# Issuing the plain transfers of an attention block from SyncE's queue instead of ScalarE's

**Profile.** The page is one execution under the profiler, slowest core; times in us unless marked ns, Lnnn a source line. Parts: engine busy times, 40 slices in busy tenths (PEclk is TensorE's granted clock), DMA queues, the critical chain, the costliest instruction groups (busy, mean ns, idle before and its releaser), DMA issues.

```text
span 3514.6 us, 77366 instructions
## 1 busy us (share of the span) xinstructions
PE 3054.9 (87%) x26216; PEld 1945.4 (55%) x26216; DVE 3247.8 (92%) x4049; ACT 2292.2 (65%) x3453; POOL 1832.5 (52%) x1543
## 2 busy tenths in 40 slices
PE   4879889888988899989888899898889888888986
PEld 3546555555555556555565555556555465555653
DVE  7999999989998999989999899998999989999984
ACT  4666666766666676666766667666666666666663
POOL 3454654646455464554746546464554646546442
PEclk9999999999999999999999999999999999999999
DMA  2899999999999999999999999999999999999997
GB/s 78 168 168 183 189 188 196 190 183 192 187 193 189 185 196 183 185 179 194 198 189 190 186 195 193 189 193 175 191 189 195 195 178 187 186 198 191 173 202 153
DMA packets 2190348, 648.05 MB, mean 184 GB/s; under 512 B 2138432, under 2 KB 2138432, under 8 KB 2189888
## 3 DMA queue, kind: packets, MB, share of 16 engines
q1 hardware_dynamic: 2138048, 548.02, 89.1%
q10 hardware_dynamic: 51840, 94.39, 9.2%
HBM read 71.84 MB, written 33.55 MB: 30 GB/s over the span
## 4 chain that ended last, share of the span: by engine, by line
DVE 41%; issue 35%; PE 10%; DMA 7%; ACT 3%; SPq 3%; ACTq 1%; DVEq 1%; POOL 0%; POOLq 0%
DVE ps L485 26%; DMA pt<-ps 7%; DVE small L472 6%; PE mix L866 4%; PE scores L882 3%; SPq L581 3%; PE acc L896 2%; DVE on_lo L492 2%; DVE part L479 2%; DVE xstat L377 2%; ACT prob L718 1%; ACT ps L724 1%; DVE rcp L481 1%; PE mix L854 1%; ACT fl L711 0%
## 5 line engine op out<-in xcount | busy, mean ns | idle before, releaser
L718 ACT ACTIVATE prob<-scores,small 128x1024 f32<-128x1024 f32 x1024 | 1140.1, 1113 | 890.6 <-DVE ps L485 808.5
L485 DVE SCALAR_TENSOR_TENSOR ps<-prob,rcp,ps 128x1024 f16<-128x1024 f32 x1024 | 1686.9, 1666 | 16.9 <-POOL ps L659 8.4
L659 POOL TENSOR_SCALAR ps<-prob,rcp 128x1024 f16<-128x1024 f32 x512 | 578.2, 1129 | 1553.6 <-DVE rcp L481 1094.9
L472 DVE TENSOR_REDUCE small<-scores 128x1 f32<-128x1024 f32 x1024 | 1204.8, 1218 | 91.4 <-PE scores L882 90.3
L896 PE MATMUL acc<-pt,v_hi 128*64 128x256 f16 x8192 | 750.3, 284 | 211.8 <-DMA pt<-ps 203.5
L724 ACT ACTIVATE ps<-prob,rcp 128x1024 f16<-128x1024 f32 x512 | 586.7, 1146 | 202.3 <-DVE rcp L481 156.1
L896 PEld LDWEIGHTS acc<-pt,v_hi 128*64 128x64 f16 x8192 | 451.3, 113 | 407.1 <-issue 393.4
L896 PE MATMUL acc<-pt,v_lo 128*64 128x256 f16 x4096 | 603.9, 282 | 0.0
L882 PE MATMUL scores<-k_hi,q_hi 64*128 64x512 f32 x2048 | 466.3, 452 | 140.5 <-ACT prob L718 135.2
L711 ACT ACTIVATE fl<-mix,bias,inv 128x512 f32<-128x512 f32 x505 | 388.6, 769 | 65.4 <-PE mix L866 61.8
L882 PE MATMUL scores<-k_hi,q_lo 64*128 64x512 f32 x2048 | 411.8, 398 | 0.0
(11 more groups left out here) (108 smaller groups left out, 3244.1 us busy)
## 6 DMA issues: line engine op xcount, KB each, us to landing
xs<-in_x ACTq DMA_DIRECT2D x120, 256.0 KB, 3.2
hs<-in_x ACTq DMA_DIRECT2D x120, 256.0 KB, 3.5
out<-hs ACTq DMA_DIRECT2D x120, 256.0 KB, 4.5
pt<-ps SPq DMA_TRANSPOSE x1024, 5.3
pt<-in_L_conv_qkv_w SPq DMA_DIRECT2D x12, 256.0 KB, 2.6
xs<-in_x SPq DMA_DIRECT2D x8, 256.0 KB, 5.1
hs<-in_x SPq DMA_DIRECT2D x8, 256.0 KB, 2.7
out<-hs SPq DMA_DIRECT2D x8, 256.0 KB, 2.1
```

The costliest lines, as they stand in the source:

```text
L472: dve.tensor_reduce(nmax[:, k % 4:k % 4 + 1], scores[:, k % RING, :], AX.X, ALU.max, negate=True).then_inc(s_max, 1)
L485: dve.scalar_tensor_tensor(out=ps[:, k % 4, 1, :], in0=prob[:, prob_slot(k), :], scalar=rcp[:, k % 4:k % 4 + 1], in1=ps[:, k % 4, 0, :], o ...
L659: pool.tensor_scalar(ps[:, k % 4, 0, :], prob[:, prob_slot(k), :], rcp[:, k % 4:k % 4 + 1], 1.0, ALU.mult, ALU.mult).then_inc(s_ph_odd, 1)
L718: act.activation(prob[:, prob_slot(k), :], scores[:, k % RING, :], ACT.Exp, bias=nmax[:, k % 4:k % 4 + 1], scale=1.0, accum_out=sums[:, k ...
```

**Starting point.**

| what | value |
|---|---|
| time, median of 3 runs | 3523.83 us (3516.77 to 3526.85) |
| the profiled execution | 3516.77 us, span 3514.6 us, granted clock 0.973 |
| VectorE (DVE) busy | 3247.8 us, 92% of the span |
| TensorE (PE) busy | 3054.9 us, 87% |
| ScalarE (ACT) busy | 2292.2 us, 65% |
| GpSimd (POOL) busy | 1832.5 us, 52% |
| HBM read, written | 71.84 MB, 33.55 MB |
| moved by DMA in all | 648.05 MB, mean 184 GB/s |

**Task.**

```python
xn = group_norm(x, gn_gamma, gn_beta)                 # 32 groups, eps 1e-5
qkv = jnp.einsum('oc,bchw->bohw', qkv_w, xn) + qkv_b[None, :, None, None]
q, k, v = jnp.split(qkv, 3, axis=1)                   # each to (b, 8, 64, 1024)
attn = jnp.einsum('bhdt,bhds->bhts', q, k) * (1.0 / np.sqrt(64))
attn = jax.nn.softmax(attn, axis=-1)
h = jnp.einsum('bhts,bhds->bhdt', attn, v).reshape(b, c, h, w)
h = jnp.einsum('oc,bchw->bohw', proj_w, h) + proj_b[None, :, None, None]
return x + h
```

**Modification.** Inside the loop over batches every plain transfer moves from the instruction stream of ScalarE into that of SyncE, with its waits. In step p they stand between the transposes of tiles 2p and 2p + 1. What is transferred, in which step and after which semaphore counts stays the same. Code at the start and the end of the kernel, which SyncE issued already, is only rewritten for the new helpers.

```diff
-        def load_x(engine, b, part):
-            c, h = divmod(part, 2)
-            hold(engine)
-            engine.dma_start(xs[:, c, h * HALF:(h + 1) * HALF],
-                             xv[b, :, c, h * HALF:(h + 1) * HALF]).then_inc(s_x_in[part], 16)
...
         @block.sync
         def _(sp):
+            def load_x(b, part):
+                c, h = divmod(part, 2)
+                hold(sp)
+                sp.dma_start(xs[:, c, h * HALF:(h + 1) * HALF],
+                             xv[b, :, c, h * HALF:(h + 1) * HALF]).then_inc(s_x_in[part], 16)
...
+            def load_residual(b, r8):
+                hold(sp)
+                sp.dma_start(buf(r8), chunk_view(xv, b, r8)).then_inc(s_res[r8 % HS], 16)
+
+            def store(b, r8):
+                hold(sp)
+                sp.dma_start(chunk_view(ov, b, r8), buf(r8)).then_inc(s_out[r8 % HS], 16)
...
                 for k in range(0, STEPS, 2):
                     p = k // 2
                     transposes(b, k)
+                    if not last and p < 2 * CB:
+                        if p == 0:
+                            sp.wait_ge(s_xlo, CB * (b + 1))
+                            hold(sp)
+                        load_x(b + 1, p)
+                    if not first:
+                        if p == 9:
+                            for r in range(HS):
+                                load_residual(b - 1, r)
+                        if p >= 2 and slot(b, p - 2)[0] == PROJ and slot(b, p - 2)[2] + HS < 8:
+                            what = slot(b, p - 2)[2]
+                            sp.wait_ge(s_out[what % HS], 16 * hs_count(b - 1, what))
+                            load_residual(b - 1, what + HS)
+                        if p >= 1 and slot(b, p - 1)[0] == PROJ:
+                            sp.wait_ge(s_split, number(b, p - 1) + 1)
+                            store(b - 1, slot(b, p - 1)[2])
+                        if p == 27:
+                            for r in range(HS):
+                                sp.wait_ge(s_out[r], 16 * HS_USES[r] * b)
+                                hold(sp)
                     transposes(b, k + 1)
...
@@ scalar, in the loop over the steps
-                    if not last and p < 2 * CB:
-                        if p == 0:
-                            act.wait_ge(s_xlo, CB * (b + 1))
-                            hold(act)
-                        load_x(act, b + 1, p)
-                    if not first:
-                        if p == 9:
-                            for r in range(HS):
-                                load_residual(act, b - 1, r)
-                        if p >= 2 and slot(b, p - 2)[0] == PROJ and slot(b, p - 2)[2] + HS < 8:
-                            what = slot(b, p - 2)[2]
-                            act.wait_ge(s_out[what % HS], 16 * hs_count(b - 1, what))
-                            load_residual(act, b - 1, what + HS)
-                        if p >= 1 and slot(b, p - 1)[0] == PROJ:
-                            act.wait_ge(s_split, number(b, p - 1) + 1)
-                            store(act, b - 1, slot(b, p - 1)[2])
-                        if p == 27:
-                            for r in range(HS):
-                                act.wait_ge(s_out[r], 16 * HS_USES[r] * b)
-                                hold(act)
```

More of the change, by code:

```diff
@@ L536, in _, with chunk_view, buf @@
                 out_low(UNITS * (B - 1) + u, parity(B - 1), u)
-        def load_x(engine, b, part):
-            c, h = divmod(part, 2)
-            hold(engine)
-            engine.dma_start(xs[:, c, h * HALF:(h + 1) * HALF],
-                             xv[b, :, c, h * HALF:(h + 1) * HALF]).then_inc(s_x_in[part], 16)
[L545 to L555, removed]
         @block.sync
         def _(sp):
+            def load_x(b, part):
[3 more added lines that the diff above has]
+                             xv[b, :, c, h * HALF:(h + 1) * HALF]).then_inc(s_x_in[part], 16)
+            def chunk_view(dram, b, r8):
+                ot, h = r8 % 4, r8 // 4
+                return dram[b, :, ot, h * HALF:(h + 1) * HALF]
+            def buf(r8):
+                return hs[:, r8 % HS, :]
+            def load_residual(b, r8):
[4 more added lines that the diff above has]
+                sp.dma_start(chunk_view(ov, b, r8), buf(r8)).then_inc(s_out[r8 % HS], 16)
             sp.dma_start(gamma_row, gamma.rearrange("(o c) -> o c", o=1).broadcast_to([P, C])).then_inc(s_par_in, 16)
@@ L565, in _ @@
                     for i in range(2 * CB):
-                        load_x(sp, 0, i)
+                        load_x(0, i)
                 if n >= WRING:
@@ L597, in _ @@
                     for i in range(HS):
-                        load_residual(sp, B - 1, i)
+                        load_residual(B - 1, i)
                 sp.wait_ge(s_split, NCH * (B - 1) + 24 + r + 1)
-                store(sp, B - 1, r)
+                store(B - 1, r)
                 if r + HS < 8:
                     sp.wait_ge(s_out[r % HS], 16 * hs_count(B - 1, r))
-                    load_residual(sp, B - 1, r + HS)
+                    load_residual(B - 1, r + HS)
             for r in range(HS):
```

**Effect.** Run time went up by 0.86%.

The kernel after the change took 3549.28 us (median of 6 runs, 3542.61 to 3558.27), the one before 3519.36 us beside it (6 runs): a ratio of 1.0086, 95% interval 1.0073 to 1.0100, so 30 us slower. The profiled execution took 3548.81 us, span 3546.7 us, granted clock 0.967.

What follows compares the result with a forecast made beforehand. It took VectorE (92% busy) and the DMA engines (queues 89.1% and 9.2%) as close to full. About 60 us of delay, 40 exposed, less about 10 returned, gave plus 30 us: 3554 us, between 3508 and 3635.

Steps and rivals of the forecast that it cites:

- The latency of the transposes matters, and ScalarE has room: Batch loop: GpSimd stood 282.3 us and TensorE 203.5 us before transposes landed, while ScalarE was 65% busy.
- Most issues run beside ScalarE's arithmetic: On ScalarE: moving most issues away frees nothing; only step 9's three residual loads hold it up.
- One more issue of about 0.4 us mostly fits between two transposes of a step: On SyncE: two transposes take 4.8 us of a step of about 6.7 us, leaving room for a copy's issue.
- Step 9, with three residual loads in a row, delays the transpose behind them by 2.5 us: Step 9 on SyncE: three loads take 2.33 us and more behind a full queue; counted as 2.5 us per batch.
- In five projection steps SyncE waits for a store to land, perhaps 1 us: Projection steps on SyncE: the next residual load waits for a store, perhaps 1 us in five steps.
- ScalarE gives back 10 of 18 us: Step 9 on ScalarE: a 1.21 us wait goes in each of 15 batches, at most 18 us, about 10 really returning.
- The sum: Whole batch loop: about 60 us of delay, two thirds exposed as 40 us, less about 10 us: plus 30 us.
- The strongest way to the other side: Single queue: transposes land sooner, TensorE's waits shrink a tenth, ScalarE's 18 us count fully: 3495 us; chance of faster 0.18.

**Why the prediction was right on the time and wrong on where it goes.**

The main cause of the 30 us: the 360 plain transfers stand in the stream of SyncE that issues the transposes, and the transposes of the odd tiles, on which TensorE and GpSimd wait, go out and land later. In the chain of work that ended last SyncE's issuing takes 17% of the span, for 3% before. A tile is ready when VectorE has written the last of it; times are means over the odd tiles, in us:

| kernel | ratio to the time before (95%) | ready to issue | ready to landing |
|---|---|---|---|
| before | 1 | 0.77 | 6.26 |
| all transfers issued by SyncE | 1.0086 (1.0073 to 1.0100) | 1.74 | 6.89 |
| only the loads of x | 1.0028 (1.0015 to 1.0041) | 1.29 | 6.63 |
| only residual loads and stores | 1.0078 (1.0052 to 1.0104) | 1.28 | 6.64 |
| only SyncE's waits, issues on ScalarE | 0.9993 (0.9980 to 1.0006) | 0.88 | 6.40 |
| all, each cut to a sixteenth of its bytes | 0.9898 (0.9873 to 0.9923) | 1.41 | 6.24 |

For the even tiles the landing comes no later (5.63 us before, 5.47 after). The last row shows that a late issue need not cost: there the transposes land as early as before. Halved transfers, twice as many issues, cost 5.1% from SyncE and 3.9% from ScalarE, so they don't show by themselves that SyncE is the dearer place.

The delay reaches VectorE in two ways. With all transfers moved its waits for scores grow by 35 us, its idle time by 24 us and its busy time by 8 us. With the loads of x alone these waits don't grow at all (90.0 us for 90.3); there VectorE is busy 15.5 us longer, as two of its instructions fall more often beside GpSimd's work, which the late transposes have put off. That the overlap is the reason is read from the trace and wasn't tested by a run.

- **"The latency of the transposes matters, and ScalarE has room": the first half right, the second too simple.** GpSimd's waits for transposes rose from 282.3 to 573.1 us. VectorE hardly waits for GpSimd's writes (8.4 us before, 6.1 after), so little of it reaches VectorE as a wait. TensorE's waits rose from 203.5 to 264.4 us. But ScalarE's 65% wasn't free room: 24 small loads a batch, added to the 24 real transfers that it issued already, made the kernel 2.7% slower, with 150.1 us in which ScalarE stood behind its issues.
- **"Most issues run beside ScalarE's arithmetic": right.** The x loads take 365 ns there at the median. Two that were looked at stand under an exponential of 1.1 us that started before.

```profile
L542 ACTq DMA_DIRECT2D xs<-in_x x120: 339/365/432, 96.9 to 3110.4; - x120
```

- **"One more issue of about 0.4 us mostly fits between two transposes of a step": this term was mis-sized.** I took the duration of an issue on ScalarE. On SyncE, behind transposes, the same load takes 770 ns at the median, and about 0.25 us passes on either side of it. In the steps with such a load 1.31 us lie between the two transposes (median), for 0.25 us before the change. So a copy takes about 1 us, not 0.4, of a step that two transposes fill to 4.8 of 6.7 us:

```profile
L544 SPq DMA_DIRECT2D xs<-in_x x128: 355/770/1242, 6.2 to 3143.1; - x128
```

  The first nine of a batch's 32 steps, eight of them with one x load, grew by 0.80 us, about 12 us in all; with these loads moved alone the kernel took 10 us more. I had counted them as nothing.
- **"Step 9, with three residual loads in a row, delays the transpose behind them by 2.5 us": wrong for the whole change.** The three loads took 1.94 us on SyncE, and the four tile pairs around them were no longer than before (0.00 us per batch). With residual loads and stores moved alone they were 0.52 us longer. That SyncE's delay and ScalarE's gain cancel there is a guess.
- **"In five projection steps SyncE waits for a store to land, perhaps 1 us": wrong in its mechanism.** With the waits alone moved to SyncE the kernel took 0.9993 of the time before. The steps with the output projection did grow, by 1.90 us per batch in tile pairs 13 to 25, where SyncE issues stores and residual loads in nine steps, six of them in a row.
- **"ScalarE gives back 10 of 18 us": the size of the wait was right, the path not shown.** Its 15 waits of about 1.2 us behind the three loads of step 9 are gone, 17.5 us in all. Tile pairs 11 and 12 were 0.47 us per batch shorter, 7 us, but with residual loads and stores moved alone, which frees ScalarE in the same way, they were 0.46 us longer.
- **The sum came out near by luck.** Over 15 batches it had nothing for the x loads, 37.5 us of delay for step 9 and 30 us for the projection steps; the stages measured about 12, 0 and 28 us, less 5 us in the last steps. It also holds slips: 15 x (2.5 + 5 x 0.4) is 67.5 us and not about 60. Two thirds of it less the 10 us that come back are 35 us and not 30. And transfers stand in 18 steps of a batch, not 22.
- **The strongest way to the other side, that on one queue a transpose lands sooner and TensorE waits less, was partly there.** A transpose does land sooner after its issue, 4.8 us at the median for 5.3. But for the odd tiles it is issued 1 us later, and TensorE's waits grew where they would have had to shrink. Its own figures, 18 us and a tenth of TensorE's 203.5 us, give 3486 us and not 3495.

The Trainium skill, "DMA: Bandwidth & Descriptors", section "Issuing engines are not separate DMA queues", says that DMAs of different engines share the same 16 DMA engines and that issuing from several saves only the sequencer's time, which is usually small relative to the DMA itself. The traces agree with the first part (98.3% of the 16 engines' time in two queues before, 99.0% in one after, same bytes). For the second part they show a case where that time isn't small: a transpose takes 2.3 us to issue and lands 4.8 us after its issue began.

**How a late transpose becomes lost time.** The end of the projection steps in one batch after the change. Columns are start, us, engine, line, instruction and, in brackets, the idle time before it and what ended it.

```profile
1960.33 2.07 POOL L683 TENSOR_SCALAR ps<-prob,rcp 128x1024 f16<-128x1024 f32 x1 [5.18 <-DMA pt<-ps]
...
1962.38 1.27 POOL L677 TENSOR_TENSOR hs<-fl,hs 128x512 f32<-128x512 f32 x1
1962.44 2.29 DVE L485 SCALAR_TENSOR_TENSOR ps<-prob,rcp,ps 128x1024 f16<-128x1024 f32 x1 [0.68 <-POOL ps L683]
...
1965.54 0.41 PE L900 MATMUL acc<-pt,v_hi 128*64 128x256 f16 x4 [2.65 <-DMA pt<-ps]
1965.85 0.58 SPq L560 DMA_DIRECT2D out<-hs  x1
...
1967.41 1.89 PE L870 MATMUL mix<-xn_hi,wt_hi 128*128 128x512 f16 x4
...
1969.09 1.42 PE L870 MATMUL mix<-xn_lo,wt_hi 128*128 128x512 f16 x4
...
1972.99 2.36 DVE L472 TENSOR_REDUCE small<-scores 128x1 f32<-128x1024 f32 x2 [2.02 <-PE scores L886]
```

GpSimd stands idle for 5.18 us until the transpose out of its buffer has landed, and VectorE waits 0.68 us for its write. GpSimd's next work (L677) then runs beside VectorE's, which takes 2.29 us for 1.27 before the change. TensorE stands 2.65 us for `pt`, and VectorE waits 2.02 us for the scores after. Not all of these 2.02 us are the wait itself: TensorE's clock was at its lower level for 3.4 us soon after it, and two groups of matmuls took 1.89 and 1.42 us, 1.24 us more together than before (1.04 and 1.03 us). The same tiles before the change:

```profile
1948.69 1.27 DVE L485 SCALAR_TENSOR_TENSOR ps<-prob,rcp,ps 128x1024 f16<-128x1024 f32 x1
...
1950.86 0.41 PE L896 MATMUL acc<-pt,v_hi 128*64 128x256 f16 x4 [1.32 <-DMA pt<-ps]
...
1952.29 1.04 PE L866 MATMUL mix<-xn_hi,wt_hi 128*128 128x512 f16 x4
...
1956.69 2.36 DVE L472 TENSOR_REDUCE small<-scores 128x1 f32<-128x1024 f32 x2 [0.46 <-PE scores L882]
```

**What stays open.** The place of the copies in a step matters little if at all: in front of both transposes the kernel was 0.67% slower (0.53 to 0.81), for 0.86% (0.73 to 1.00) between them. How much of the cost is time to issue and how much is the copies' bytes in the same ring isn't settled: with the transfers cut to a sixteenth of their bytes, the rest left out, the changed kernel was 1.0% faster than the one before, and the same cut with ScalarE issuing wasn't run. How much is TensorE's lower clock isn't known either.

**What to carry to other kernels.**

The busy shares don't show how full an issuing stream is: add up the issue durations on it, with the gaps between, against the step. A copy costs there what it takes behind that stream's own transfers, not what it took elsewhere. Judge a change of the order by when the needed transfers land after their data is ready, and not by when they are issued. In this kernel plain copies were best left out of the stream whose transfers the next engine waits for, and in one piece, since a transfer split in two cost about 4 points on either engine. And look at the busiest engine's busy time as well as its waits: a late neighbour can lengthen its instructions.

**What the runs showed of the hardware.**

- The time to issue a transfer isn't one figure. An x load of 256 KB took 365 ns at the median on ScalarE and 770 ns on SyncE between transposes. Of three residual loads in a row the third took 1.32 us on ScalarE. Small loads of 16 KB added on ScalarE took 0.54 us at the median and up to 2.36 us.
- Before the change the transposes of even tiles took 1.84 us to issue on the mean and those of odd tiles, issued 0.25 us behind the even one (median), 3.31 us.
- VectorE's write of the lower part (L485) took 1.27 us on the mean where GpSimd worked beside it for at most 0.1 us, and 1.91 us where it did so for longer (632 of 1024 tiles before the change, 682 after).
- TensorE's clock fell after one of its waits. In the stretch shown above TensorE had stood 2.65 us until 1965.54; about 1 us later its granted clock was at half, the lower of its two levels, 1.2 GHz. Stretches of the kernel after (busy us of each engine, then granted clock, DMA share, GB/s):

```profile
1966.40:1969.90 3.50, 3.50 (x18) 1.50 (x15) 3.50 (x3) 2.21 (x4) 3.12 (x3) 0.51 1.09 236
1957.90:1964.90 7.00, 4.99 (x38) 2.58 (x33) 6.28 (x8) 4.58 (x8) 3.31 (x2) 1.00 1.04 192
```

  Over the whole run the stretches at the lower level add up to 191 us before, 238 us after, and 404 us with every transfer halved on SyncE. TensorE's busy time rose with them, from 3054.9 to 3068.1 us after the change. In the stretch shown this is a cost on top of the wait itself, but no run took it away by itself, so its share of the 30 us isn't known. With the loads of x alone on SyncE the low stretches were 193 us, and that kernel was 0.28% slower all the same.
